# Row maxima enter the score product as two float16 rows in place of three, in a fused attention and expert kernel

**Profile.** The page is one execution under the profiler, slowest core; times in us unless marked ns, Lnnn a source line. Parts: engine busy times, 40 slices in busy tenths (PEclk is TensorE's granted clock), DMA queues, the critical chain, the costliest instruction groups (busy, mean ns, idle before and its releaser), DMA issues. The chain is left out here.

```text
span 2940.1 us, 58492 instructions
## 1 busy us (share of the span) xinstructions
PE 2800.5 (95%) x18752; PEld 1425.7 (48%) x18752; DVE 2651.2 (90%) x8449; ACT 1782.9 (61%) x4125; POOL 1061.1 (36%) x1295
## 2 busy tenths in 40 slices
PE   5899999999999999999999999999999999999987
PEld 2234545545455554545554455554545555455545
DVE  7899999999999999999899999999999999998855
ACT  1466565666756666575666766666575666756650
POOL 3254333343433434334343423434333343423110
PEclk8799999999999999999999999999999999999998
DMA  3112021120212112021110212112021110212000
GB/s 128 35 49 76 20 80 34 46 58 27 77 34 66 37 41 73 20 81 34 50 54 30 73 34 72 31 41 73 20 81 37 50 51 30 77 30 59 2 30 15
DMA packets 136930, 143.84 MB, mean 49 GB/s; under 512 B 29080, under 2 KB 111280, under 8 KB 136368
## 3 DMA queue, kind: packets, MB, share of 16 engines
q1 hardware_dynamic: 135168, 135.88, 15.3%
q10 hardware_dynamic: 1456, 4.23, 0.4%
HBM read 88.11 MB, written 50.33 MB: 47 GB/s over the span
## 5 line engine op out<-in xcount | busy, mean ns | idle before, releaser
L848 ACT ACTIVATE weights<-bank 128x512 f32<-128x512 f32 (+3 forms) x3072 | 1286.5, 496 | 687.0 <-PE bank L1205 679.0
L977 DVE CUSTOM_DVE_ANT_0 bank<-bank,far_q 128x384 f32<-128x384 f32 (+3 forms) x2048 | 949.6, 520 | 70.0 <-PE bank L1189 56.9
L980 DVE TENSOR_REDUCE maxima<-bank 128x1 f32<-128x512 f32 x1024 | 643.1, 683 | 6.7 <-PE bank L1189 4.7
L1227 PE MATMUL attend<-weights,values 128*32 128x512 f32 (+3 forms) x6144 | 635.6, 499 | 7.4 <-POOL weights L767 5.8
L767 POOL TENSOR_SCALAR_AFFINE_SELECT weights<-weights 128x512 f32<-128x512 f32 x512 | 323.8, 639 | 872.2 <-ACT weights L848 869.9
L1189 PE MATMUL bank<-k_stack,q_stack 48*128 48x512 f16 (+3 forms) x3072 | 511.6, 333 | 41.3 <-DVE maxima L977 12.3
L1205 PE MATMUL bank<-q_stack,k_stack 51*128 51x512 f16 (+3 forms) x3072 | 495.3, 330 | 8.6 <-DMA q_stack<-lowrows 5.4
L1189 PEld LDWEIGHTS bank<-k_stack,q_stack 48*128 48x128 f16 x3072 | 164.0, 94 | 458.8 <-issue 143.7
L1129 PE MATMUL bank<-wexp_hi,zT_hi 128*128 128x512 f32 x1024 | 341.0, 414 | 0.9 <-DVE maxima L977 0.2
L1205 PEld LDWEIGHTS bank<-q_stack,k_stack 51*128 51x128 f16 x3072 | 156.9, 94 | 376.4 <-issue 165.6
L1129 PE MATMUL bank<-wexp_lo,zT_hi 128*128 128x512 f32 x1024 | 319.3, 393 | 0.0
(11 more groups left out here) (115 smaller groups left out, 2909.4 us busy)
## 6 DMA issues: line engine op xcount, KB each, us to landing
parts_scratch<-parts SPq DMA_DIRECT2D x128, 256.0 KB, 2.1
q_stack<-parts_scratch SPq DMA_DIRECT2D x384, 64.0 KB, 2.2
k_stack<-parts_scratch SPq DMA_DIRECT2D x384, 64.0 KB, 2.2
x_in<-in_x SPq DMA_DIRECT2D x64, 256.0 KB, 3.0
z<-in_x SPq DMA_DIRECT2D x32, 512.0 KB, 4.3
out<-z SPq DMA_DIRECT2D x32, 512.0 KB, 2.9
q_stack<-lowrows SPq DMA_DIRECT2D x384, 4.0 KB, 1.7
z<-in_w_exp ACTq DMA_DIRECT2D x1, 1024.0 KB, 4.9
```

Source lines behind the costliest of these rows:

```text
L848: act.activation(weights[:, n % NW, hh, c0:CH], bk[bank(c.seg, step)][:, c0:CH], ACT.Exp, scale=DH ** -0.5).then_inc(S["weights_ready"], 1)
L977: dve.tensor_tensor_reduce(out=b[:, 0:w], in0=b[:, 0:w], in1=far_q[:, CH - w:CH], scale=1.0, scalar=-SENTINEL, op0=ALU.add, op1=ALU.max, a ...
L980: dve.tensor_reduce(dst, b[:, 0:w], AX.X, ALU.max).then_inc(fr, 1)
L1227: last = pe.matmul(pv[32 * j:32 * j + 32, c0:CH], values[:, (s + 1) % SLOTS, o:o + 32], weights[:, n % NW, j, c0:CH], start=kb == 0, stop= ...
```

**Starting point.**

| what | value |
|---|---|
| time, median of 3 executions | 2942.26 us (2939.76 to 3778.07) |
| profiled execution, its own time | 2941.85 us |
| span of the profiled execution | 2940.1 us |
| granted TensorE clock, mean | 0.983 of full |
| TensorE matmul busy | 2800.5 us (95%) |
| VectorE busy | 2651.2 us (90%) |
| ScalarE busy | 1782.9 us (61%) |
| GpSimd busy | 1061.1 us (36%) |
| DMA, `q_stack<-lowrows` (the rows of maxima) | 384 transfers, 4.0 KB each, 1.7 us to landing |

**Task.**

```python
q, k, v = jnp.split(x @ W_qkv, 3, axis=-1)          # B=16, T=1024, 16 heads of 16
q, k = _rope(q, k)
att = jnp.einsum('bhtd,bhsd->bhts', q, k) / math.sqrt(DH) + mask      # causal
w = jax.nn.softmax(att, axis=-1)
y = jnp.einsum('bhts,bhsd->bhtd', w, v)
...
x = _layernorm(x + y @ W_o)
gate = jax.nn.softmax(x @ Wg + bg); top 2 of 8, normalized to sum 1
out = sum over the 2 chosen experts e of gate[e] * (x @ We[e].T + be[e])
x = _layernorm(x + out)
```

**Change tried.** The splitting of the row maxima has two steps instead of four on VectorE. Before, the maximum was divided by 2^15 and rounded to float16, the remainder divided by 2^5 and rounded, and the second remainder rounded. Now it is divided by 2^15 and rounded, and the remainder is rounded. Two rows instead of three are copied to each half of the query stack, so there are 4 transfers for each stack instead of 6, and the ST product has 50 rows instead of 51. The order of all steps and the choice of banks stay.

```diff
-MAX_STEPS = (2.0 ** 15, 2.0 ** 5, 1.0)
+MAX_STEPS = (2.0 ** 15, 1.0)
...
-    "YT": 1, "WO": 2, "N2": 1, "MT": 3, "GA": 3, "GB": 6, "MOE": 1,
+    "YT": 1, "WO": 2, "N2": 1, "MT": 1, "GA": 3, "GB": 6, "MOE": 1,
...
-        maxrow = lowrows[0:QUAD * TILES, 0:3 * P // 2].bitcast(FP16).rearrange("p (a q) -> p a q", a=3)
+        maxrow = lowrows[0:QUAD * TILES, 0:P].bitcast(FP16).rearrange("p (a q) -> p a q", a=len(MAX_STEPS))
...
-                                            for part in (1, 2)):
+                                            for part in range(1, len(MAX_STEPS))):
...
-            pool.wait_ge(S["stepped"], 2 * PAIRS + 1)
+            pool.wait_ge(S["stepped"], PAIRS * (len(MAX_STEPS) - 1) + 1)
...
-                    src, rest_of = b[0:QUAD * TILES, 0:P], b[0:QUAD * TILES, P:2 * P]
+                    src = b[0:QUAD * TILES, 0:P]
                     link(c, step, dve.tensor_scalar(maxrow[:, 0], src, 1.0 / MAX_STEPS[0], None, ALU.mult))
-                    link(c, step, dve.scalar_tensor_tensor(out=rest_of, in0=maxrow[:, 0], scalar=-MAX_STEPS[0], in1=src,
-                                                           op0=ALU.mult, op1=ALU.add))
-                    link(c, step, dve.tensor_scalar(maxrow[:, 1], rest_of, 1.0 / MAX_STEPS[1], None, ALU.mult))
-                    dve.scalar_tensor_tensor(out=maxrow[:, 2], in0=maxrow[:, 1], scalar=-MAX_STEPS[1], in1=rest_of,
+                    dve.scalar_tensor_tensor(out=maxrow[:, 1], in0=maxrow[:, 0], scalar=-MAX_STEPS[0], in1=src,
                                              op0=ALU.mult, op1=ALU.add).then_inc(fr, 1)
```

**Forecast.** VectorE was taken as nearest to setting the pace, busy 163.9 of 176 us a batch, with TensorE ahead in some stretches. The sum was 2942 - 27 (VectorE) - 2 (transfers) = 2913 us, range 2898 to 2938 us.

**Outcome.** New time over old: 0.9960, so close to no change.

The changed kernel took 2930.38 us (median of 7 executions, 2929.56 to 2931.78) against 2942.69 us for the kernel before (median of 7 executions). The ratio is 0.9960, with a 95% interval of 0.9948 to 0.9972. So it is faster by 12.3 us, clearly, but well within 2%; forecast were 29 us. (One execution of the kernel before took 3778 us, a disturbed one that the ratio leaves out; without it the median before is 2942.5 us.) The profiled execution took 2929.56 us, its span 2927.8 us.

What follows compares the result with a forecast made beforehand.

Steps and rivals of the forecast that it cites:

- What is removed: In each of 64 MT steps, two short VectorE operations (283 and 278 ns) and their gaps go, 40.3 us in all.
- the share of it that reaches the end: Of the 40.3 us removed from VectorE in the MT steps, two thirds, 27 us, were expected to shorten the kernel.
- 63.0 us of waits for one group of the maxima: TensorE was said to wait this long for VectorE to empty banks, behind one group of the maxima alone.
- The kind of loss: The rest of the 40.3 us is lost where VectorE next waits for a product TensorE couldn't have begun earlier.
- The 2 us for the rows: Transfers of the maxima fall from 384 to 256; the first score product hardly waits for them; counted as 2 us.
- The one row less of the product: One row less of 51 in the ST product, counted as nothing.
- The way to a slower kernel: Static order fits old durations: a B product overtakes an ST product ScalarE awaits, VectorE waits more than it saved; 2955 us.

**Why the prediction was wrong, and what of it held.**

The kernel got faster by 12.3 us, from 2942.69 to 2930.38 us. The forecast was 2913 us, 29 us faster. So the direction was right, and the time lies in the range that was named (2898 to 2938 us), but the gain is less than half of what was forecast.

**What is removed held.** The prediction counted 0.63 us for two VectorE operations and their gaps at each of the 64 places where the row maxima are split, 40.3 us in all. The starts of VectorE's instructions in the two traces differ by 0.63 us more behind each place.

**The step that failed was the share of it that reaches the end.** The prediction let two thirds pass, 27 us. It gave no working for this share; ahead of it stood averages, VectorE busy for 163.9 of 176 us in a batch and TensorE's waits for it. About 10 us passed, a quarter: with all the removed operations put back and the two rows kept, the kernel took 2939.15 us, against 2930.38 us without them and 2941.14 us for the kernel before beside it. The main cause of the small result is this: in a steady batch only one of four such places, that of stack 0, lies where TensorE waits for VectorE. With the two operations put back there alone, the kernel took 2938.29 us and lost 9.4 of its 12.3 us (7.9 us if the two medians are subtracted, and not each one's difference to the kernel before beside it). With them put back in both places of stacks 2 and 3, 31 of the 64 places, it lost 0.7 us, which is nothing measurable. Behind stack 2's place, TensorE has a float32 projection of 1.89 us to finish before the next product of queries and keys, and VectorE's wait for that product grew from 0.88 to 1.50 us, by the 0.62 us that the place became shorter. Behind stack 3's place it is the same with two further projections, in two waits of 0.28 and 0.26 us that weren't there before. When these projections and one more were cut from about 1.9 to about 0.6 us each, the same operations in all places were worth 24.2 us (2932.94 less 2908.76 us) instead of 10.3 us. This shows the cause.

**A row was read for what it isn't.** The prediction took 63.0 us of waits for one group of the maxima as TensorE waiting for VectorE. That row is one of weight loads, which run ahead of the matmuls and overlap them; the matmuls themselves waited 0.7 us for the same group, in 2 waits. The row that mattered was on the matmul side: 14 waits for VectorE's sums of the experts, 8.2 us, one behind stack 0's place in each steady batch. All 14 are gone in the changed kernel, and they are back, 8.4 us, with the operations put back at stack 0's place alone. The steady batches gave 9.3 us.

**The kind of loss was named, its size was not read.** The prediction said that the rest is lost where VectorE next waits for a product that couldn't have been begun earlier. That is what happened behind stacks 2 and 3. But the share was not taken from what follows each of the four places. The trace before had the answer for stack 2: an idle 0.88 us of VectorE right behind the last operation of the place, released by TensorE, in 13 of 14 steady batches (1.04 us in the other). A wait that follows at once and isn't set off by the operations ahead of it takes all that they save.

**Behind stack 1's place, the third loss was not foreseen.** There VectorE reached its small gate operations 0.63 us sooner, beside GpSimd's masking; two of them took 395 and 313 ns instead of 206 and 192 ns on average, and a product was waited for 0.17 us more. With the removed operations put back there, the durations were the old ones and the kernel lost only 1.3 us (nothing, if the medians are subtracted). That the masking holds them up is argued from the times; no run took it away.

**The 2 us for the rows came out near, in part by luck.** Four transfers instead of six for each stack shortened the wait of the very first score product from 4.65 to 3.37 us, by 1.28 us, once. With all VectorE operations put back the kernel was 2.0 us faster than before, but at a ratio of 0.9994 with an interval that includes 1, and with a granted clock that returned to full sooner in the start. So 1.3 us are shown, and the other 0.7 us are not. The one row less of the product was counted as nothing; on TensorE the groups of that product have 494.8 us against 495.3 us.

**The way to a slower kernel did not come about.** It supposed that VectorE would wait for TensorE more than it had saved. VectorE did wait 17.4 us more for the products of queries and keys, out of 40.3 us saved.

**What to carry to other kernels.**

In a kernel whose two main engines take turns at being ahead, the busy share says little of what a saving is worth. Go to each place where the changed instruction runs, follow its engine to its next wait for another engine, and ask whether that one had been waiting for this engine in turn; if not, the saving ends there. Count the other engine's waits on its matmuls and not on its weight loads: here 8.2 us of matmul waits were close to the 9.3 us gained in the steady batches, and 63.0 us of weight-load waits were not. When the same change sits in several places, cost them one by one, and test them by putting the old work back in one place at a time.

**What the runs showed of the hardware that was not expected.**

An operation of VectorE on 128 partitions x 32 elements with two inputs in SBUF, 0.19 to 0.21 us long, took 0.42 and 0.63 us when it ran beside a masking of GpSimd (0.65 us), and ended at most 0.1 us behind it. So a saving on VectorE can be spent on an overlap with GpSimd, which is busy for only 36% of the span here. The same projection took 1.89 us on TensorE in float32 (8 recorded matmuls) and 0.62 us in bfloat16 (4), both at full granted clock.
